# A graph network on one core: the stages between the passes unrolled, with products and norms shared with ScalarE

## The edit

The passes' own instructions are left as they are, except that `aggregate` takes the tensor it adds into: sums for a1 (its memset now covers 256 of 268 columns), and X for a4 (no memset). All stages between the passes lose their loops: every group is written out, counts are plain numbers, and the relays on POOL are gone.

- p0: blocks are loaded from x in DRAM, in two buffers, and turned from there; rows has two buffers; four PSUM slots for turning and four for products; weights and the first load are ordered anew. VectorE adds L0's bias to X in this stage.
- f0 (finish_first): the operations on 28 columns run once on 196; own rows and T have two buffers, loaded two groups ahead; ScalarE does the product (L1413 before) as 28 instructions per group, `scale_on_scalar`, and the applies of the norm with Identity; no bias operation.
- perceptron: z is made in place in sums, the first norm's and the second norm's applies are ScalarE's, at the steps of `norms`; the projection turns from X.
- f2 (finish_second): T is turned from SBUF, bias and relu come with the copy from PSUM, VectorE scales and averages, and adds L2's second bias to X.
- f3 (finish_third): the first group is cut into two and five blocks, X is turned from SBUF, TensorE starts once the first cut is done; the norm is VectorE's.
- last_norm: no addition of sums; ScalarE applies.

The core of the diff, cut:

```diff
+    def apply(self, act, n, a, z, y):
+        act.wait_ge(self.coef_ok, n + 1)
+        for b in range(a, z):
+            last = act.activation(y(b), y(b), ACT.Identity, scale=self.inv[:, b:b + 1],
+                                  bias=self.shift[:, b:b + 1])
+        last.then_inc(self.applied, 1)
...
     def evacuate(self, act, n):
+        c, k = divmod(n, GROUP)
+        if k == 0 and c >= 2:
+            act.wait_ge(self.put[c % 2], 16 * (c // 2))
...
+    def scale_on_scalar(self, act, c):
+        act.wait_ge(self.rows_in[c % 2], 16 * (c // 2 + 1))
+        a, z = self.cuts[c]
+        for k in range(z - a):
+            for h in range(HEADS):
+                i = (a + k) * HEADS + h
+                last = act.activation(self.T[:, c % 2, k, h * CH:(h + 1) * CH],
+                                      self.own_rows[:, c % 2, k, h * HC + 1:h * HC + 1 + CH],
+                                      ACT.Copy, scale=self.self_w[:, i:i + 1])
+        last.then_inc(self.scaled, 1)
...
+def finish_first(nc, sem, g, tag, guard):
...
+                for c in range(GROUPS + 2):
+                    if c < GROUPS:
+                        if c >= 2:
+                            act.wait_ge(summed, c - 1)
+                        at.scale_on_scalar(act, c)
+                    if c >= 2:
+                        ln.apply(act, c - 2, *cuts[c - 2], x)
+                    if 1 <= c <= GROUPS:
+                        ln.root(act, c - 1, *cuts[c - 1])
...
+                for c, (a, z) in enumerate(cuts):
+                    w.step(dve, at.average(dve, w, c))
+                    dve.tensor_tensor(g.X[:, a:z, :], g.X[:, a:z, :], at.value(c), ALU.add)\
+                        .then_inc(summed, 1)
+                    if c:
+                        ln.factors(dve, w, c - 1, *cuts[c - 1])
+                    ln.spread(dve, w, a, z, x)
...
+def finish_second(nc, sem, g, tag, guard, bias, next_bias, then):
...
+                    at.scale_on_vector(dve, c)
+                    at.average(dve, w, c).then_inc(averaged, 1)
+                    if c == 0:
+                        pr.prepare(dve)
+                    dve.tensor_tensor(g.X[:, a:z, :], g.X[:, a:z, :],
+                                      next_sb[:, :].unsqueeze(1).to_broadcast([P, GROUP, DIM]),
+                                      ALU.add).then_inc(biased, 1)
...
+def finish_third(nc, sem, g, tag, guard, rel):
...
+                ln.root(act, 0, *cuts[0])
+                tr.copy_turned(act, 0)
+                for j in range(BLOCKS):
+                    if j in opens and opens[j] + 1 < len(cuts):
+                        n = opens[j] + 1
+                        ln.root(act, n, *cuts[n])
+                    if j + 1 < BLOCKS:
+                        tr.copy_turned(act, j + 1)
+                    tr.evacuate(act, j)
...
 def perceptron(nc, sem, g, W1, b1, W2, b2, eps, gamma, beta, then):
...
+                def norms(c, k):
+                    if c == 1 and k == 3:
+                        ln1.root(act, 0, *span(0))
+                    if c == 1 and k == 5:
+                        ln1.apply(act, 0, *span(0), r)
+                    if c == 1 and k == 8:
+                        ln2.root(act, 0, *span(0))
+                    if c >= 2 and k == 2:
+                        ln1.root(act, c - 1, *span(c - 1))
+                    if c >= 2 and k == 4:
+                        ln2.apply(act, c - 2, *span(c - 2), x)
+                    if c >= 2 and k == 5:
+                        ln1.apply(act, c - 1, *span(c - 1), r)
+                    if c >= 2 and k == 8:
+                        ln2.root(act, c - 1, *span(c - 1))
...
+                for c in range(GROUPS):
+                    dve.wait_ge(evac, (c + 1) * GROUP)
+                    dve.tensor_tensor(rc, rc, with_b2[:, :, :], ALU.add).then_inc(added, 1)
+                    ln1.spread(dve, w, a, z, r)
+                    if c:
+                        ln2.factors(dve, w, c - 1, *span(c - 1))
+                    if c + 2 < GROUPS:
+                        make_z(c + 2)
+                    ln1.factors(dve, w, c, a, z)
+                    if c + 1 < GROUPS:
+                        with_bias(c + 1)
+                    dve.wait_ge(ln1.applied, c + 1)
+                    w.step(dve, dve.tensor_tensor(rc, rc, every(1), ALU.mult))
+                    w.step(dve, dve.tensor_tensor(rc, rc, every(2), ALU.add))
+                    dve.scalar_tensor_tensor(
+                        out=g.X[:, a:z, :], in0=rc, scalar=0.0, in1=g.X[:, a:z, :], op0=ALU.max,
+                        op1=ALU.add).then_inc(used, 1)
+                    ln2.spread(dve, w, a, z, x)
```

More of the change, by code:

```diff
@@ L489, in store @@
-    def store(self, sp, c):
[L490 to L538, removed]
+    def store(self, sp, c):
+        sp.wait_ge(self.evac, (c + 1) * GROUP)
+        sp.dma_start(self.g.table[c * GROUP * P:(c + 1) * GROUP * P, :]
+                     .rearrange("(b p) r -> p b r", p=P), self.rows[:, c % 2, :, :])\
+            .then_inc(self.put[c % 2], 16)
@@ new lines, in copy @@
+    def copy(self, act, n, bias=None):
+        act.wait_ge(self.turned, n + 1)
+        if n >= self.slots:
+            act.wait_ge(self.mult, n - self.slots + 1)
+        to, of = self.yT[:, n % self.slots, :], self.p_t[:, n % self.slots, 0:DIM]
+        if bias is None:
+            act.activation(to, of, ACT.Copy).then_inc(self.copied, 1)
+            return
+        for i in range(2):
+            last = act.activation(to[:, i * P:(i + 1) * P], of[:, i * P:(i + 1) * P], ACT.Relu,
+                                  bias=bias[:, i:i + 1])
+        last.then_inc(self.copied, 1)
@@ L1023, in _, with aggregate @@
                     blk = turn(q, q // SLOTS, q % SLOTS, blk, last=q == BATCHES - 1)
[L1027 removed]
+def aggregate(nc, sem, g, tag, table, rows, weights, into):
     OHS = RING
@@ L1431, in _ @@
-                if then:
-                    pr.split(dve)
+                w = Own(own)
+                at.weights(dve, w)
+                for n, (a, z) in enumerate(cuts):
+                    at.scale_on_vector(dve, n)
+                    w.step(dve, at.average(dve, w, n))
+                    dve.tensor_tensor(g.X[:, a:z, :], g.X[:, a:z, :], at.value(n), ALU.add)\
+                        .then_inc(summed, 1)
+                    dve.wait_ge(summed, n + 1)
+                    ln.spread(dve, w, a, z, x)
+                    ln.factors(dve, w, n, a, z)
+                    ln.apply_on_vector(dve, n, a, z, x, done)
@@ L1572, in _ @@
+                c = GROUPS - 1
+                ln1.root(act, c, *span(c))
+                ln2.apply(act, c - 1, *span(c - 1), x)
+                ln1.apply(act, c, *span(c), r)
+                project_group(c - 1)
+                ln2.root(act, c, *span(c))
+                ln2.apply(act, c, *span(c), x)
+                project_group(c)
             @block.vector
             def _(dve):
-                pr.prepare(dve)
-                dve.wait_ge(loaded, 16 * 8)
-                o = Own(own)
@@ L1577, in _ @@
-                o.step(dve, dve.tensor_scalar(one_eps[:, :], one_eps[:, :], 1.0, None, ALU.add))
+                w = Own(own)
                 def every(i):
```

889 lines of the change are left out of this document (464 added, 425 removed).

## The program it belongs to

```python
edge_index = jnp.stack([src, dst])
x = _layernorm(x + _L0_gnn_ref(x, edge_index, W, att_src, att_dst, bias))
x = _layernorm(x + _L1_gnn_ref(x, edge_index, W1, b1, W2, b2, eps, gamma, beta))
x = _layernorm(x + _L2_gnn_ref(x, edge_index, W1, att_src1, att_dst1, b1, W2, att_src2, att_dst2, b2))
x = _layernorm(x + _L3_gnn_ref(x, weight, edge_weight1, src, dst, edge_type_16))
```

## Baseline

| | us |
|---|---|
| the runs, median | 7241.6 |
| the profiled execution, own time | 7239.65 |
| its span | 7237.7 |
| PE busy | 4566.9 (63%) |
| DVE (VectorE) busy | 4409.2 (61%) |
| POOL (GpSimd) busy | 4199.4 (58%) |
| ACT (ScalarE) busy | 3078.1 (43%) |

### Its profile

The page is one execution under the profiler, slowest core; times in us unless marked ns, Lnnn a source line. Parts: engine busy times, 40 slices in busy tenths (PEclk is TensorE's granted clock), DMA queues, the critical chain, the costliest instruction groups (busy, mean ns, idle before and its releaser), DMA issues. The chain is left out here.

```text
span 7237.7 us, 97535 instructions
## 1 busy us (share of the span) xinstructions
PE 4566.9 (63%) x17068; PEld 3313.9 (46%) x17068; DVE 4409.2 (61%) x15255; ACT 3078.1 (43%) x11915; POOL 4199.4 (58%) x4426
## 2 busy tenths in 40 slices
PE   3677777424444457677777467777779996454543
PEld 2444444213333346454454345444458885333332
DVE  2588788864444457778777667787851102554546
ACT  1577777400000014688787357777743331000000
POOL 0577777347777730777777067777720004777774
PEclk9777777667777778777777777777789998766666
DMA  3455555333333321444444344444445444333333
GB/s 109 149 165 160 165 160 165 113 93 105 105 105 105 105 66 72 136 139 136 138 139 137 111 130 139 136 139 138 136 132 171 169 164 126 105 104 105 105 105 93
DMA packets 446514, 918.24 MB, mean 127 GB/s; under 512 B 83768, under 2 KB 270405, under 8 KB 446181
## 3 DMA queue, kind: packets, MB, share of 16 engines
q0 software_dynamic: 211632, 594.38, 29.6%
q1 hardware_dynamic: 234565, 320.40, 13.4%
HBM read 721.94 MB, written 168.54 MB: 123 GB/s over the span
## 5 line engine op out<-in xcount | busy, mean ns | idle before, releaser
L714 POOL DMA_INDIRECT sb_a_rows<-gat_rows,sb_src_rows x2637 | 2517.1, 955 | 1457.9 <-issue 1258.2
L815 ACT ACTIVATE sb_a_rows<-sb_a_rows,sb_a_ex 128x65 f32<-128x65 f32 x10548 | 2546.9, 335 | 5.7
L785 PE MATMUL ps_a_psum<-sb_a_rows,sb_a_onehot 128*128 128x268 f32 x5274 | 2003.8, 528 | 392.1 <-DVE sb_a_onehot L827 215.6
L1073 PE MATMUL ps_a_psum<-sb_a_rows,sb_a_onehot 128*128 128x256 f32 x3516 | 1058.0, 469 | 1315.3 <-DMA sb_a_rows<-node_rows,sb_src_rows 738.8
L785 PEld LDWEIGHTS ps_a_psum<-sb_a_rows,sb_a_onehot 128*128 128x128 f32 x5274 | 1230.6, 255 | 922.1 <-DVE sb_a_onehot L827 643.1
L1073 PEld LDWEIGHTS ps_a_psum<-sb_a_rows,sb_a_onehot 128*128 128x128 f32 x3516 | 813.0, 241 | 1560.4 <-issue 1332.1
L1060 POOL DMA_INDIRECT sb_a_rows<-relation_rows,sb_rel_rows x879 | 833.5, 948 | 1024.6 <-ACTq L1050 757.1
L1104 DVE TENSOR_TENSOR sb_sums<-sb_sums,ps_a_psum 128x256 f32 x1758 | 735.3, 418 | 764.2 <-PE ps_a_psum L1073 745.8
L1060 POOL DMA_INDIRECT sb_a_rows<-node_rows,sb_src_rows x879 | 832.2, 947 | 447.3 <-issue 267.4
L846 DVE TENSOR_TENSOR sb_sums<-sb_sums,ps_a_psum 128x268 f32 x2460 | 1053.0, 428 | 36.4 <-PE ps_a_psum L785 22.5
L827 DVE TENSOR_SCALAR sb_a_onehot<-sb_iota_f,sb_place 128x128 f32<-128x128 f32 x2637 | 801.4, 304 | 37.1 <-issue 35.7
(11 more groups left out here) (192 smaller groups left out, 3392.0 us busy)
## 6 DMA issues: line engine op xcount, KB each, us to landing
relation_rows<-sb_rel_out SPq DMA_DIRECT2D x98, 1024.0 KB, 4.4
sb_a_turned<-edge_to_node SPq DMA_DIRECT2D x118, 480.0 KB
sb_a_rows<-gat_rows,sb_src_rows POOLq DMA_INDIRECT x2637
sb_a_places<-places_in_block SPq DMA_DIRECT2D x59, 480.0 KB
edge_to_node<-sb_a_turned SPq DMA_DIRECT2D x59, 480.0 KB
gat_rows<-sb_p_rows SPq DMA_DIRECT2D x21, 938.0 KB, 4.3
sb_f_own_rows<-gat_rows SPq DMA_DIRECT2D x21, 938.0 KB
sb_a_rows<-node_rows,sb_src_rows POOLq DMA_INDIRECT x879
```

The costliest lines, as they stand in the source:

```text
L714: pool.indirect_dma_start(out=G[:, q % SLOTS, k, :], out_offset=None, in_=g.table, in_offset=bass.IndirectOffsetOnAxis(ap=g.rows[:, q * K ...
L785: nc.tensor.matmul(p_sum[:, k % OHS, 0:ROW], onehot[:, k % OHS, :], G[:, b, k, :], start=True, stop=True).then_inc(summed, 1)
L815: last = act.activation(part, part, ACT.Copy, scale=ex[:, b, k * HEADS + h:k * HEADS + h + 1])
L1073: nc.tensor.matmul(p_sum[:, k % OHS, 0:DIM], onehot[:, k % OHS, :], G[:, b, k, :], start=True, stop=True).then_inc(summed, 1)
```

## Expected

POOL's gathers bound the unchanged passes; each stage between barriers has its own bound, so gains add: -25 (p0), -51 (f0), +15 (mlp), -81 (f2), -7 (f3), -29.5 (end), +2 = -176.5 from 7239.65, giving 7063 us, range 7015 to 7115.

## Measured

Faster: a run takes 2.3% less time than it did.

The changed kernel takes 7075.65 us (median of four runs, 7073.69 to 7077.39) for 7242.03 before (also four runs): a ratio of 0.977, 95% interval 0.975 to 0.979. The forecast was 7063 in a range of 7015 to 7115. Its span is 7074.5 us, 163.2 less than before; the sum had said 176.5. The 13 us between them are small partly by luck: one step was 25 us short of its forecast, and others, f3, f2 and the end above all, went some 13 us beyond theirs.

A forecast was written before the change was run, and what follows sets the result against it.

The forecast's parts named there:

- following both queues through seven groups: f0: ScalarE's and VectorE's queues followed group by group put the last apply at +89.6 us, the stage at about 95.
- The rule on VectorE: f0: the skill's rule keeps additions and multiplications on VectorE; by it 14.8 us a group, f0 29 us longer.
- Root 2: mlp: the second norm's square root on ScalarE was to stand some 6 us for VectorE, the projection queued behind it.
- the 10.5 us taken for the projection: mlp: the projection's share of a forecast 37.2 us period, against 29.8 before.
- the weights' landing: f3: the 4 MB of weights, behind and beside own rows, were to be there at +18.5 us, a gain of 11.5.
- The stall behind four banks: f3: PE fills four banks and stands about 3.8 us, as root 1 on ScalarE precedes block 0's evacuations.
- the rival of starved queues: f3: unrolled code starves PE's queue; from a pitch of 0.276 us the kernel is slower, say 7270 us; chance 0.03.
- (a): f0, mlp, end: ScalarE's applies are cheap, 0.28 to 0.30 us each, giving 7038 us; chance 0.15.
- (b): f0, mlp, end: ScalarE's small SBUF operations don't overlap, 0.335 and 0.63 us each, giving 7106 us; chance 0.12.
- (c): f0, mlp, end: Identity needs another table than Sqrt, adding table loads of 1.28 us, giving 7129 us; chance 0.08.
- (d): f2 and p0: DMA becomes the bound, 9.1 us a group for load plus store, +15 us, giving 7078; chance 0.11.

The follow-up runs named there:

- the last run: The changed kernel with earlier loads in f0, perceptron applies on VectorE, p0's weights first and f3's weights in parts: 6965.95 us, ratio 0.962 to the kernel before.

## Review

### Why the prediction was right, and where it was not

**The passes** hold to 0.1 us of 5517; that gains simply add was right, here and in the last run.

**f0 missed by half: -26 for -51.** Its durations held: products 0.242 us each, applies 0.51 a block where I had taken 0.49, 10.2 to 10.4 us of ScalarE's work a group. The step that failed is "following both queues through seven groups". There were three queues. SP's was not followed, and in it a load stands behind a store that waits for the end of ScalarE's work. In f2 the prediction did note that the load of c+3 is queued behind a store; there the store waits for evictions and the load has 9 us. From group 3 on the period was 17.9 us for 10.6, and ScalarE was busy 61% of the window and not over 90%. That the queue held this time is shown by the run with earlier loads (120.0 to 89.4 us, 30.6) and the one with a third buffer (nothing). It cost more than the 25 us that are missing, as the rest of f0's sum was about 6 us too long: with early loads the first product starts at +4.9 for +7, groups stand 10.2 us apart for 10.6, and the last apply ends at +83.2 for +89.6.

**The rule on VectorE in f0.** The prediction gave VectorE with both product and applies 29 us more. That pair was not run. With the product alone there f0 is 23.5 us shorter than the change, and 6 longer than the change with early loads: the rows' price of the product was right, and the result hung on the queue. For the pair I estimate 148 us, the 131.2 and seven times 2.35 us of applies: 22 more than with early loads, yet 7 less than the change as it was written. So by this estimate even the pair would have beaten the change, because its loads would not have stood behind ScalarE's products.

**mlp: +14.6 for +15, by its own steps.** Root 2 waits 4.2 to 5.7 us (6 forecast), turns are 35.5 to 36.8 us apart (37.2). That it costs more than its idle time through the clock was in the 10.5 us taken for the projection, from a row of a turn that also followed an idle stretch; what the stage would be without the wait was therefore set too high in the expectation of the later root (20 to 28 us of gain, 37 measured).

**f2: -83 for -79.** VectorE's work is 8.0 us a group, with 0.2 to 1.0 us of waiting for own rows in four groups, 2.3 us in all, as allowed; PE needs no DMA any more. The stage without its drain is 83.5 us where the sum had 86.8, most of it at the start.

**f3: -13.4 for -7.** The term that was mis-sized is the weights' landing. I took +18.5 us, which is 3 us more than issue plus the 14.6 us of the earlier trace rows, for the rows in their way; PE has them 14.7 us after their issue at 5209.62, and the first relation matmul stands at +15.6. The stall behind four banks was there, 2.3 us for 3.8. Together 4.4 of the 6.4 us; 1.6 more lie in the drain of the pass ahead, 30.6 us from the last gather to f3's first instruction for 32.3. That is chance and no gain: in the other profiled executions the drain of this pass lies anywhere from 30.7 to 32.7 us. The pitch is 0.220 us (689.7 by 3136), as in the loop (688.6), so the rival of starved queues is out, and with it the only one that was slower.

**p0: -22.8 for -25.** The weights, queued behind the first blocks of x, made the first product +13.5 us for +11. **The end: -32.8 for -29.5**; the tail from the last apply's end to the end of the span is 7.3 us, and VectorE finished each group's spread and factors in 3.4.

**The rivals.** (a) and (b) needed a ScalarE apply of 0.28 or 0.63 a block, and (b) products of 0.335 each; the lines view of f0 in the changed kernel settles both, and (c):

```profile
L1235 ACT ACTIVATE sb_f_t<-sb_f_own_rows,sb_f_self_w 128x64 f32<-128x64 f32 x196 | 47.4, 333 | 37.8 <-DMA sb_f_own_rows<-gat_rows 37.8
L459 ACT ACTIVATE sb_x<-sb_x,sb_f_shift,sb_f_inv 128x256 f32<-128x256 f32 x49 | 24.8, 587 | 3.5 <-DVE sb_f_shift L451 3.5
L445 ACT ACT_TABLE_LOAD x1 | 1.3, 1283 | 0.0
```

24.8 us for 49 is 0.506 each, 0.587 where one stands alone, and 47.4 us for 196 products is 0.242 each. There is one table load in the stage, ahead of the first root and none between the roots and the applies, where the loop had seven: Identity and Sqrt share a table. The Trainium skill, "ScalarE: Activation LUTs", under what a table load costs, has 186 ns plus 0.833 ns a column, and 93 ns more per operand that is a pointer. From these figures I estimate 585 ns for 256 columns and two pointers; the trace has 587. (d), DMA as the bound, is out: f2 ran at a DMA share of 0.53 and p0 at 0.55.

### What to carry to other kernels

Follow the issuing engine's queue like any other: for every load, name what stands ahead of it and what that waits for; a free buffer is worth nothing behind a store that waits. Where ScalarE takes work from VectorE, ask which wait in ScalarE's own queue that work is put ahead of, and place each cross-engine wait where its operand is already there, not where it falls in the loop. A wait on TensorE's path of some 5 us costs more than itself, as the clock falls with it: here 1.5 to 2.9 us more.

### What the runs showed of the hardware

After an idle stretch of 4.7 us ahead of a projection TensorE is at its lower clock: the next four matmuls of 264 columns take 2.13 us and not 1.16, and projections behind idle stretches of 4.7 to 6.2 us take 9.1 to 10.5 us and not 7.6. In f3's first 15 us the DMA engines were busy at a share of 0.99 and moved 312 GB/s; the 4 MB of weights were there 14.7 us after their issue, beside own rows. Straight-line code for the whole of f3, 3232 matmuls and as many weight loads, ran at the pitch of the loop, 0.220 us.
